# Convolution with one tap per matmul, the pair's two batches in the column halves of one bank

## The diff under test

Each matmul of the convolution now holds one tap, with 64 columns of weights, and the pair's two batches take turns in the two halves (rows_of(h)) of one bank. ScalarE alone copies the bank out, and combine becomes the helper "back", three transposes. VectorE's copies are gone. The loads of the first weights are cut at a quarter in place of a half. Fillers that wait for a layer norm's input are defined, of which the new order uses A1.k2 and A2.k2; it has the fillers S.k1, k2, k5, k6, k8, k9, k11 where there were S.k0 to S.k11, and new ones S.j0 and S.j2 into PS6. The whole ORDER is rearranged; its first lines after the change are shown, and the two others in which fillers stand.

```diff
+    A0.sq A0.conv0a S.band A0.conv0b A0.conv1a A0.conv1b A0.win A1.sq A0.combine A1.conv0a A1.conv0b A1.conv1a
+    A0.norm0 A0.t1 A0.proj A1.conv1b A0.sc0 A1.win A0.sc1 A0.sc2 S.w0 S.b0 S.b1 A1.combine S.b2 A0.exp A0.values
+    A2.sq S.k1 S.k2 S.k5 A0.pv A1.norm0 A1.t1 A0.v A1.proj S.k6 A1.sc0 A1.sc1 A0.norm1 A1.sc2 A0.t2 S.k8 S.k9 A1.exp
+    S.b3 A0.router A1.values A0.up0 A1.pv A0.up1 A0.ffn_down A0.rank A0.fback A1.v A1.norm1 A2.conv0a A2.conv0b
+    A1.k2 A1.t2 A0.norm2 A1.router A1.up0 A1.up1 A1.rank B0.t3 A1.ffn_down S.k11 A1.fback A1.norm2 B0.dx0 B0.dx1
...
+    A2.v A3.sq B1.t4 A2.norm1 B0.embed B0.eback B1.dy0 A2.k2 A2.t2 A2.router B0.norm5 B0.twice6 B1.dy1 B0.x5 A2.up0
...
+    B1.ex B1.gate X0.0 S.j0 A3.combine A3.norm0 X0.1 B1.gT B1.gA S.j2 B1.gB B1.gC X0.2 B2.t3 Y0.0 B2.dx0 B2.dx1
...
                 if pair >= 2:
-                    sp.wait_ge(pe["conv"], G * (pair - 1) if pair == 2 else G * pair)
-                for h in range(G):
-                    sp.dma_start(AL[AHEAD[pair]]["xT"][:, h, :], x_T[:, pair * G + h, :]).then_inc(xT_in[AHEAD[pair]][h], 16)
+                    sp.wait_ge(pe["conv"], pair - 1 if pair == 2 else pair)
+                for h in range(G):
+                    sp.dma_start(AL[AHEAD[pair]]["xT"][:, h, :], x_T[:, pair * G + h, :]).then_inc(xT_in[AHEAD[pair]], 16)
...
             cw = 2 * TAPS * D
-            for k in range(2):
-                sp.dma_start(pack_sb[0][:, cw // 2 * k:cw // 2 * (k + 1)], packs[0][:, cw // 2 * k:cw // 2 * (k + 1)]).then_inc(conv_in[k], 16)
-                sp.dma_start(AL[0]["xT"][:, k, :], x_T[:, k, :]).then_inc(xT_in[0][k], 16)
+            sp.dma_start(pack_sb[0][:, 0:cw // 4], packs[0][:, 0:cw // 4]).then_inc(conv_in[0], 16)
+            load_xT(0)
...
+            def fill(bank, n):
+                for _ in range(n):
+                    mm(bank[:, 64:512], bandr[:, 0:128], bandr[:, 128:576], start=True, stop=True)
...
+            def fill_t2(pair):
+                te.wait_ge(ve_s["res1"], pair + 1)
+                fill(a_bank(pair)[0], 3)
...
-            def conv(h, half, pair):
-                bank, xT = a_bank(pair)[h], AL[AHEAD[pair]]["xT"]
-                if pair == 0 and h == 0:
-                    te.wait_ge(conv_in[half], 16)
-                if half == 0:
+            def conv(part, pair):
+
+                bank, xT = a_bank(pair)[0], AL[AHEAD[pair]]["xT"]
+                if part == 0:
+                    if pair == 0:
+                        te.wait_ge(conv_in[0], 16)
                     if pair >= 2:
                         te.wait_ge(ve_s["fy"], 1 if pair == 2 else pair)
                         te.wait_ge(ac["fyT"], 1 if pair == 2 else pair)
-                    te.wait_ge(xT_in[AHEAD[pair]][h], 16 * TURN[pair])
-                for k in range(TAPS // 2 * half, TAPS // 2 * (half + 1)):
-                    last = mm(bank[:, 0:TT + 1], conv_w[:, 2 * D * k:2 * D * (k + 1)],
-                              xT[:, h, 2 * k:2 * k + TT + 1], start=(k == 0), stop=(k == TAPS - 1))
-                if half == 1:
+                    te.wait_ge(xT_in[AHEAD[pair]], 32 * TURN[pair])
+                if part == 1 and pair == 0:
+                    te.wait_ge(conv_in[1], 16)
+                for k in range(4 * part, min(4 * part + 4, KW)):
+                    for h in range(G):
+                        last = mm(bank[rows_of(h), 0:TT], conv_w[:, D * k:D * (k + 1)], xT[:, h, k:k + TT],
+                                  start=(k == 0), stop=(k == KW - 1))
+                if part == 3:
                     last.then_inc(pe["conv"], 1)
 
             def win(pair):
...
                 bank, sqs = a_bank(pair)[1], AL[AHEAD[pair]]["sqs"]
-                te.wait_ge(ac["cslo"], G * pair + G)
-                te.wait_ge(ve_s["cshi"], G * pair + G)
...
-                    te.wait_ge(pack_in[0], 16)
-                bank, cs = a_bank(pair)[0], AL[AHEAD[pair]]["cs"]
-                for h in range(G):
-                    te.wait_ge(ac["cslo"], G * pair + h + 1)
-                    te.wait_ge(ve_s["cshi"], G * pair + h + 1)
-                    for i in range(NT):
-                        q = tile_q(h, i)
-                        last = mm(bank[0:TP, D * q:D * (q + 1)], cs[:, h, tok(i)], eye2, start=True, stop=True)
-                last.then_inc(pe["comb"], 1)
+                    te.wait_ge(pack_in[1], 16)
+                te.wait_ge(ac["cs"], pair + 1)
+                back(a_bank(pair)[0], AL[AHEAD[pair]]["cs"], pe["comb"])
 
             def t1(pair):
...
-                    for _ in range(3):
-                        mm(PS[7][:, D:D + 448], bandr[:, 0:128], bandr[:, 128:576], start=True, stop=True)
+                    fill(PS[7], 3)
+                if part[0] == "j":
+                    fill(PS[6], 3)
 
             run(stages, experts, set_up)
 
...
-            def conv(h, pair):
-                se.wait_ge(pe["conv"], G * pair + h + 1)
-                act(AL[AHEAD[pair]]["cs"][0:D, h, :], a_bank(pair)[h][0:D, 0:TT], ACT.Copy).then_inc(ac["cslo"], 1)
+            def conv(pair):
+                from_bank(AL[AHEAD[pair]]["cs"], a_bank(pair)[0], pair, pe["conv"], ac["cs"])
...
-
-            def conv(h, pair):
-                dv.wait_ge(pe["conv"], G * pair + h + 1)
-                V.tensor_copy(AL[AHEAD[pair]]["cs"][D:128, h, :], a_bank(pair)[h][D:128, 1:TT + 1]).then_inc(ve_s["cshi"], 1)
...
```

More of the change, by code:

```diff
@@ new lines @@
+    A2.sq S.k1 S.k2 S.k5 A0.pv A1.norm0 A1.t1 A0.v A1.proj S.k6 A1.sc0 A1.sc1 A0.norm1 A1.sc2 A0.t2 S.k8 S.k9 A1.exp
+    S.b3 A0.router A1.values A0.up0 A1.pv A0.up1 A0.ffn_down A0.rank A0.fback A1.v A1.norm1 A2.conv0a A2.conv0b
+    A1.k2 A1.t2 A0.norm2 A1.router A1.up0 A1.up1 A1.rank B0.t3 A1.ffn_down S.k11 A1.fback A1.norm2 B0.dx0 B0.dx1
+    B0.usum A2.conv1a A2.conv1b S.w1 S.w2 A2.win S.w3 B0.denoms B1.t3 B0.carry0 A2.combine S.w4 B0.carry1 B1.dx0
+    B1.dx1 A2.norm0 B0.gram0 B1.usum A2.t1 B0.gram1 A2.proj A2.sc0 S.w5 B1.denoms S.w6 A2.sc1 B1.carry0 B1.carry1
@@ new lines @@
+    S.w7 A2.sc2 B0.linear B1.gram0 B0.norm4 B1.gram1 A2.exp A2.values B1.linear B0.t4 A2.pv B0.dy0 B1.norm4 B0.dy1
+    A2.v A3.sq B1.t4 A2.norm1 B0.embed B0.eback B1.dy0 A2.k2 A2.t2 A2.router B0.norm5 B0.twice6 B1.dy1 B0.x5 A2.up0
+    A2.up1 A2.rank A2.ffn_down B0.split B1.embed A2.fback B0.t5 B0.logits B0.ex B1.eback B0.gate B1.norm5 A3.conv0a
+    A3.conv0b A3.conv1a B0.gT B0.gA B1.twice6 B1.x5 B1.split A2.norm2 A3.conv1b A3.win B1.t5 B0.gB B1.logits B0.gC
+    B1.ex B1.gate X0.0 S.j0 A3.combine A3.norm0 X0.1 B1.gT B1.gA S.j2 B1.gB B1.gC X0.2 B2.t3 Y0.0 B2.dx0 B2.dx1
@@ new lines @@
+    A3.t1 Z0.0 X0.3 B2.usum A3.proj Y0.1 X0.4 A3.sc0 X0.5 B2.denoms X0.6 A3.sc1 B2.carry0 B2.carry1 X0.7 A3.sc2
+    A3.exp X0.8 Z0.1 B2.gram0 B2.gram1 A3.values Z0.2 B2.linear Z0.3 B2.norm4 Y0.2 A3.pv Y0.3 X0.9 A3.v B2.t4 Y0.4
+    B2.dy0 A3.norm1 Z0.4 B2.dy1 A3.t2 X0.10 A3.router X0.11 A3.up0 B2.embed A3.up1 A3.rank B2.eback Z0.5 X0.12 Y0.5
+    X0.13 X0.14 B2.norm5 Z0.6 B2.twice6 B2.x5 Y0.6 A3.ffn_down X0.15 A3.fback B2.split Y0.7 Z0.7 A3.norm2 X1.0 X1.1
+    B2.t5 X1.2 XF0 B2.logits X1.3 B2.ex Y1.0 X1.4 Y1.1 Z1.0 X1.5 X1.6 X1.7 B2.gate B2.gT Y1.2 B2.gA B2.gB X1.8 B2.gC
@@ new lines @@
+    Z1.1 Y1.3 Z1.2 Z1.3 Z1.4 B3.t3 X1.9 X1.10 Z1.5 B3.dx0 X1.11 B3.dx1 Y1.4 B3.usum Y1.5 X1.12 X1.13 X1.14 X1.15
+    Y1.6 B3.denoms Z1.6 B3.carry0 B3.carry1 Z1.7 X2.0 X2.1 Y1.7 B3.gram0 B3.gram1 XF1 B3.linear X2.2 X2.3 Y2.0 Z2.0
+    X2.4 X2.5 B3.norm4 B3.t4 Y2.1 Z2.1 B3.dy0 B3.dy1 Z2.2 X2.6 X2.7 B3.embed Y2.2 B3.eback Z2.3 X2.8 X2.9 Y2.3
+    B3.norm5 X2.10 X2.11 B3.twice6 Z2.4 B3.x5 Y2.4 X2.12 X2.13 B3.split Z2.5 X2.14 Y2.5 Z2.6 X2.15 B3.t5 Y2.6
+    B3.logits Z2.7 X3.0 B3.ex B3.gate X3.1 Y2.7 XF2 X3.2 B3.gT Z3.0 Z3.1 X3.3 B3.gA Y3.0 B3.gB B3.gC Z3.2 X3.4 X3.5
@@ L100 @@
+    X3.6 Y3.1 Y3.2 Z3.3 X3.7 X3.8 X3.9 X3.10 Z3.4 Z3.5 X3.11 Y3.3 Y3.4 X3.12 X3.13 Y3.5 X3.14 X3.15 Y3.6 Y3.7 Z3.6
+    Z3.7 XF3
 """.split()
@@ L154, in build @@
         LN = (0, 1, 2, 4, 5, 6)
-        XT, CS, PR, HT, GD, WB = G * XC, G * TT, Q * TT, G * HC * TT, G * 2 * TT, G * T
+        XT, CS, PR, HT, GD, WB = G * XC, TT, Q * TT, G * HC * TT, G * 2 * TT, G * T
         HID = 2 * G * HC * TT
@@ L188, in lane_a @@
             v["xnat"] = put("xnat", G * XJ * CIN)[0:XP].rearrange("p (h j c) -> p h j c", h=G, j=XJ)
-            v["cs"] = put("cs", CS).rearrange("p (h t) -> p h t", h=G)
+            v["cs"] = put("cs", CS)
             v["probs"] = token_tiles(put("probs", PR), TT)
@@ L255, in build @@
         x_in = [sem(f"x_in{n}") for n in range(2)]
-        xT_in = [[sem(f"xT_in{n}{h}") for h in range(G)] for n in range(2)]
+        xT_in = [sem(f"xT_in{n}") for n in range(2)]
         pack_in, out_st = [sem(f"pack_in{n}") for n in range(len(widths))], sem("out_st")
@@ L268, in build @@
         ac = {n: sem("act_" + n) for n in (
-            "sq", "cslo", "xnT", "gq", "exp", "attT", "fyT", "vstT", "x2T", "hT", "vT", "u", "us", "naT", "x5T", "x5hi", "ex", "gsT",
```

(49 more changed lines are left out.)

## What the kernel has to compute

```python
def _L0_tok_ref(inputs, kernel, scale, bias):      # inputs (8, 375, 128), kernel (15, 128, 64)
    dot = jax.lax.conv_general_dilated(inputs, kernel, window_strides=(1,), padding='VALID',
                                       dimension_numbers=('NWC', 'WIO', 'NWC'))
    sq = jnp.sum(inputs * inputs, axis=-1)
    cs = jnp.cumsum(jnp.pad(sq, ((0, 0), (1, 0))), axis=1)
    win = cs[:, k:] - cs[:, :-k]
    norm_x = jnp.sqrt(win + EPS)[..., None]
    return scale * (dot / norm_x) + bias

h = _L0_tok_ref(x, L0_tok_kernel, L0_tok_scale, L0_tok_bias)
h = h + _L0_attn_ref(_layernorm(h), ...)     # masked attention
h = h + _L0_ffn_ref(_layernorm(h), ...)      # top-k tokens through a small network
h = h + _L1_attn_ref(_layernorm(h), ...)     # a recurrence over tokens
h = h + _L1_ffn_ref(_layernorm(h), ...)      # 8 experts, the best 2 of each token
```

## Where the time went without the edit

| | before |
|---|---|
| time, median of 3 runs | 352.82 us (348.23 to 354.42) |
| profiled execution | 350.69 us, span 348.5 us |
| mean granted TensorE clock | 0.931 |
| TensorE matmul busy | 308.6 us (89%) |
| TensorE weight load busy | 190.0 us (55%) |
| VectorE busy | 210.4 us (60%) |
| ScalarE busy | 157.5 us (45%) |
| GpSimd busy | 107.7 us (31%) |

### Profiler output for the unedited kernel

One profiled execution on the slowest core, in us unless ns is written; L12 is line 12 of the kernel. 1 busy time (PEld: TensorE's weight loads), 2 busy tenths in 40 slices (PEclk: granted clock), 3 DMA queues, 4 the chain that ended last, 5 costly groups with the idle time before them and its releaser, 6 DMA issues.

```text
span 348.5 us, 4912 instructions
## 1 busy us (share of the span) xinstructions
PE 308.6 (89%) x1568; PEld 190.0 (55%) x1568; DVE 210.4 (60%) x812; ACT 157.5 (45%) x368; POOL 107.7 (31%) x128
## 2 busy tenths in 40 slices
PE   5998799699987988588899999998799999999993
PEld 3565555354474665245595557553456766566661
DVE  0153635875877986899753386795946655662222
ACT  1512315423233221423456745467776045788670
POOL 0033202042568332613432021264052133612321
PEclk9999579996999999969955999999999999999998
DMA  7980000000020000000000000000000000000000
GB/s 220 368 314 0 4 0 0 2 1 0 0 90 0 4 0 0 2 1 0 0 3 0 1 2 0 0 3 0 3 20 0 3 1 21 2 0 2 21 1 23
DMA packets 3401, 9.69 MB, mean 28 GB/s; under 512 B 600, under 2 KB 2108, under 8 KB 3120
## 3 DMA queue, kind: packets, MB, share of 16 engines
q1 hardware_dynamic: 3376, 9.38, 8.1%
HBM read 8.63 MB, written 0.74 MB: 27 GB/s over the span
## 4 chain that ended last, share of the span: by engine, by line
PE 58%; DVE 17%; issue 6%; ACT 5%; POOL 3%; POOLq 0%; DVEq 0%
PE PS L672 10%; PE PS L689 9%; PE PS L390 6%; PE PS L409 6%; PE PS L574 4%; PE PS L396 3%; PE PS L650 3%; PE PS L467 2%; DVE stats L899 2%; PE PS L477 2%; PE PS L378 2%; PE PS L543 2%; DVE u L1105 2%; PE PS L438 1%; PE PS L733 1%
## 5 line engine op out<-in xcount | busy, mean ns | idle before, releaser
L860 ACT ACTIVATE hid_room<-PS,b1f 128x363 f32<-128x363 f32 x128 | 63.4, 569 | 31.5 <-PE PS L672 26.9
L1277 POOL TENSOR_TENSOR roots<-roots,mhalf 121x6 f32<-121x6 f32 x24 | 34.9, 1454 | 99.2 <-DVE roots L914 84.4
L672 PE MATMUL PS<-x5T,w1s 128*128 128x364 f32 x256 | 57.1, 358 | 0.9 <-ACT hid_room L860 0.8
L672 PEld LDWEIGHTS PS<-x5T,w1s 128*128 128x128 f32 x256 | 42.3, 195 | 16.9 <-ACT hid_room L860 9.5
L689 PE MATMUL PS<-hid_room,pack 128*64 128x363 f32 x256 | 46.8, 490 | 0.5 <-DVE outb L1233 0.5
L1363 POOL TENSOR_TENSOR pack<-pack 128x363 f32<-128x363 f32 x28 | 23.7, 848 | 65.1 <-DVE pack L1226 65.1
L1226 DVE SCALAR_TENSOR_TENSOR pack<-PS,pack,gate_room 128x363 f32<-128x363 f32 x32 | 19.0, 594 | 40.0 <-PE PS L689 40.0
L409 PE MATMUL PS<-xT,pack 128*128 128x364 f32 x96 | 32.0, 489 | 4.0 <-DMA xT<-in_x_T 4.0
L689 PEld LDWEIGHTS PS<-hid_room,pack 128*64 128x64 f32 x256 | 16.2, 138 | 19.8 <-issue 15.4
L409 PEld LDWEIGHTS PS<-xT,pack 128*128 128x128 f32 x96 | 18.5, 198 | 15.4 <-DMA pack<-in_pack 4.0
L574 PE MATMUL PS<-u 128*121 128x363 f32 (+2 forms) x72 | 16.3, 375 | 0.7 <-DVE u L1105 0.6
(11 more groups left out here) (230 smaller groups left out, 541.5 us busy)
## 6 DMA issues: line engine op xcount, KB each, us to landing
pack<-in_pack SPq DMA_DIRECT2D x1, 2036.0 KB, 11.7
pack<-in_pack SPq DMA_DIRECT2D x1, 1556.0 KB, 14.9
xT<-in_x_T SPq DMA_DIRECT2D x6, 189.0 KB, 4.0
xnat<-in_x_nat SPq DMA_DIRECT2D x3, 336.0 KB
pack<-in_pack SPq DMA_DIRECT2D x1, 703.0 KB, 8.7
out_dram<-outb SPq DMA_DIRECT2D x4, 168.0 KB
pack<-in_pack SPq DMA_DIRECT2D x1, 609.0 KB, 6.5
pack<-in_pack SPq DMA_DIRECT2D x2, 256.0 KB, 3.5
```

What stands on the lines that cost most here:

```text
L672: last = mm(PS[bank][:, 0:TW], w1s[:, part, e, 128 * c:128 * (c + 1)], x5T[pair % 2][:, h, :], start=(part == 0), stop=(part == 1))
L860: act(hid[:, e % 2, h, c, :], PS[UP_BANKS[HC * UNITS * pair + k]][:, 0:TT], ACT.Gelu, bias=b1f[:, HC * e + c:HC * e + c + 1]).then_inc(ac[ ...
L1277: P.tensor_tensor(s["rstd"][:, :], s["ve"][:, :], mhalf[0:TP, :], ALU.pow).then_inc(ln_rs[n], 1)
```

## Expected

Up to about 165 us the chain between TensorE and the other engines was taken to bound the kernel, then nearly full TensorE. 352.8 less 5 (combine), 1.5 (copies) and 1 (order) gave 345.3 us, range 336 to 354 us.

## Timing with the edit

New time over old: 0.9854, so faster.

| | before | after |
|---|---|---|
| time, median of 20 runs each | 352.02 us (347.34 to 356.63) | 348.50 us (341.68 to 353.40) |
| ratio after to before | | 0.9854, 95% interval 0.9807 to 0.9901 |
| profiled execution | 350.69 us, span 348.5 us | 350.02 us, span 348.2 us |
| mean granted TensorE clock in it | 0.931 | 0.906 |
| TensorE matmul / VectorE busy | 308.6 / 210.4 us | 311.9 / 206.4 us |

The change gains 1.5%, about 5 us, less than the 2% that was held likeliest.

What follows compares the result with a forecast made beforehand.

Steps and rivals of the forecast that it cites:

- the 2% that was held likeliest: Whole kernel: faster by over 2% at chance 0.52, within 2% 0.35, slower by over 2% 0.13.
- The convolution's own matmuls: TensorE's convolution: 30 half-width matmuls make 9.75 us a pair against 9.80 us before, so nothing gained.
- Combine: Behind the convolution: three transposes replace six matmuls, 0.57 us against 2.54 us; taken as 1.3 us a pair, 5 us in all.
- VectorE's copies: Eight copies of 0.54 us, 4.3 us in all, go; most run beside TensorE's convolution, so 1.5 us gained.
- The order with its fillers: New places of fillers and new order decide the clock; up to 5.8 us could be won at 180 to 200 us, 1 us taken.
- The reason given for it: The order's 1 us was to come from a higher granted TensorE clock, 0.71 from 180 to 200 us before.
- The rival: Expert stage: new order adds a half-clock stretch of about 15 us, kernel about 360 us; slower by over 2% given 0.13.

## Review

### Why the prediction came out in time but not in its terms

The main cause of the gain is the convolution's form, and in it what stands behind the matmuls: the copy out of the bank and combine. With the new convolution alone, in the old order, the kernel took 348.21 us (ratio 0.9906); with the new order alone it took 355.19 us (1.0135); with both, 344.62 us (0.9866) beside them. With two-engine copying and the six-matmul combine put back behind the new matmuls it took 355.86 us (1.0149), and the gain was gone. Compared at equal granted clock, which is an estimate, these two cost 6 to 7.5 us of the 8 to 9 us by which the whole old convolution is slower in this order.

- The convolution's own matmuls were put at no gain, 9.75 us a pair against 9.80 us. In one order the second pair measured 9.60 us against 10.18 us, 15 places in place of 16, as the halves run side by side: 0.58 us there, some 2.3 us in all four at that rate; an estimate at equal clock leaves 1 to 2.5 us for them and the loads together. The new form came near its price of 9.75 us; the old one was priced too low, at 4.90 us a batch, where its eight matmuls took 5.06 to 5.16 us.
- Combine was put at 1.3 us a pair, 5 us in all, from two rows at different clocks (0.50 and 1.00, as the trace has them). In one order the first two pairs measured 0.89 us at full clock and 1.71 us at half clock, and all four 5.2 us, so the stage's own length was right. But with six matmuls in place of the transposes, and nothing else undone, the changed kernel lost 0.2% by its ratio, and about 3 us at equal granted clock (an estimate from executions of both at like clocks: 346.38 us against 341.28 and 341.68 us at 0.939, 348.38 us against 346.03 us at 0.925). The step that failed is to count all of a stage's length as the end's: about 3 of the 5 us reached it. TensorE then waits longer for VectorE: the next product in its order, the attention's with the probabilities, waited 2.89 us where it had waited 2.47 us.
- VectorE's copies were put at 1.5 us, because most of them run beside the convolution. Engine time was counted, and the wait was missed: the window sums use the second bank, which held a batch's convolution before, so they and everything behind them in TensorE's order waited for both engines to copy it out, 1.6 us in the kernel before, half of it put down to VectorE's copy of 0.54 us and half to ScalarE's. Copying with two engines again, with the window sums made to wait, cost 1.4%, about 4.8 us, and 3 to 3.5 us at equal clock (an estimate); but there these waits add up to 4.5 us, against 2.3 us with the whole old convolution in the same order. So the old copies probably cost less than this run lost, and whether 1.5 us was too little for them stays open, as does how much of the loss is the wait and how much VectorE's longer queue.
- The order with its fillers was put at 1 us of gain, by way of the clock. Alone, with the old convolution, it costs 1.35%, 4.7 us, where the forecast judged it by itself. It fits the new form: it places the fourth pair's window sums directly behind the convolution, which is free only where the sums do not wait for the copy (with the old convolution they waited 0.68 us there); the old order had B1's t5, logits, ex and gate between them, which hid the copy. The rest of the 4.7 us was not traced. With the new form the ratios do not resolve it, 0.9866 against 0.9906; at equal clock it gains about 1.5 us (an estimate). The reason given for it did not show: beside each other, the executions of the kernel before had a mean clock of 0.925, with the new convolution alone 0.921, with the order alone 0.916, with both 0.926.

The sum of 345.3 us lay 3.2 us under the measured 348.50 us and inside the range of 336 to 354 us, with a gain of 1.5% where over 2% was held likelier than within 2%. Combine was taken too high and the convolution's matmuls too low, and the order's 1 us came near what it gains at equal clock, where the clock can have no part in it; that the sum came so close is in part luck. The rival, a further stretch at half clock in the experts, did not happen as stated: in the profiled executions the 20 us from 180 us have a clock of 0.71 before and 0.83 after.

### What to carry to other kernels

Price a copy out of a bank by who waits for the bank and by what stands ahead of it in its engine's queue, not by its busy time: where the next stage was made to wait for it, 0.54 us of VectorE brought up to 2.1 us of TensorE's idle time. When two operands fit the halves of one bank, look at who shared the freed bank: here the window sums no longer wait, 1.6 us in the kernel before. Before a part's loss of 0.2% is called nothing, compare executions at equal clock: here it was about 3 us, an estimate. An order that was made for one form of a stage has to be judged together with it: the same list was 1.35% slower with the old form.

### What the runs showed of the hardware

Two profiles of the same changed kernel differ by 8.7 us of span, and their granted clocks with them. Windows of the second profile (compare the two lines of after in the first section):

```profile
30.00:45.00 15.00, 14.31 (x78) 10.53 (x77) 7.82 (x40) 6.06 (x26) 4.82 (x6) 0.66 0.01 2
180.00:200.00 20.00, 19.97 (x113) 12.70 (x111) 13.22 (x35) 13.20 (x31) 2.33 (x4) 1.00 0.00 1
```

From 180 to 200 us TensorE is busy throughout in both, with 91 records at a clock of 0.83 and 113 at 1.00. Over the twenty executions of the changed kernel the mean clock went from 0.897 to 0.939 and the span from 351.6 to 339.9 us; between these two ends 0.01 of clock goes with about 2.8 us. That spread is over twice the gain of the change.
